# Attention steps of a Macaron block on Trainium2: a PSUM copy issued one step later on ScalarE, a reciprocal behind the maximum on VectorE

## The chip, the cores and the metric

The kernel runs on one core of one Trainium2 chip. The metric is the device time of one execution in microseconds (us); lower is better.

## The reference

A Macaron block on x of 2 batches, 1024 tokens and 128 channels, in float32: half a mixture-of-experts attention layer, a causal attention layer, and half a mixture-of-experts attention layer again. The change touches the middle one:

```python
q = (x @ Wq).reshape(b, n, 16, 64).transpose(0, 2, 1, 3) * 64 ** -0.5
kv = concatenate([null_kv, x @ Wkv], axis=1)          # one head of keys = values, 1 + 1024 rows
sim = einsum('bhid,bjd->bhij', q, kv)                 # causal mask, the null key always visible
out = einsum('bhij,bjd->bhid', softmax(sim), kv)
x = x + out.reshape(b, n, 1024) @ Wout                # x was layer-normalized on the way in
```

The layers ahead and behind (`ffn(0)`, `ffn(1)`) compute `x + 0.5 * ffn(layernorm(x))` with gated mixtures of four experts' weights; they aren't touched.

## The kernel before

The program of each engine is written out by hand, with semaphores between them. All three stages use all engines: `ffn(0)`, `attention()`, `ffn(1)`.

The attention stage handles 2 batches of 16 heads. Two heads make a pair (`pg` counts the 16 pairs), and a pair has 16 steps: `STEPS` holds for each step the query half (`qh`), the head of the pair (`hh`) and the tile of 128 queries (`qt`). Steps 0 to 3 and 4 to 7 are the two heads over the first four query tiles, 8 to 11 and 12 to 15 over the last four. Query tile `qt` sees 1 + 128 (qt + 1) keys, so a step has 129 to 513 keys up to step 7 and 641, 769, 897 or 1025 after it. For a step t:

- TensorE multiplies queries and keys into one of two PSUM regions (`a_score_tile`, lines 1320 to 1327). It waits for the exponential of step t - 2, which frees the region.
- VectorE takes the negated row maximum out of PSUM (`a_maximum`, L992).
- ScalarE writes exp(score - maximum) to one of 8 slots in SBUF and the row's sum, with a second short instruction that reads the sum out (`a_exps`, L677).
- VectorE takes the reciprocal of the sum (`a_recip`, L997), two steps later.
- GpSimd multiplies the probabilities by it (`normalize`, L590 for the null key's column `p0`, then L592 for the rest).
- TensorE transposes the probabilities, rows 0 to 63 into one PSUM bank and rows 64 to 127 into another, 2 (qt + 1) transposes (`a_transposes`, L1341). It is issued four steps later, ahead of the score product of that step, and waits for the multiply and for both copies of the step before, which free the banks.
- VectorE copies the first bank to SBUF (`a_evac`, L1003), ScalarE the second (`a_evac`, L683).

Between the steps TensorE issues the products of the pair before with the values (`a_values`, L1357, in steps 0, 1, 4, 5, 8 and 12), and two projections for the queries of the pair after (`queries`, L1303, in steps 3 and 6). Each projection is copied out of PSUM by ScalarE (`query_0`, L665) and VectorE (`query_1`, L986) in the step after. VectorE also takes the value products out (`o_evac`, L1008, in steps 2 and 13).

Each engine runs its list in order. What TensorE issues in step t is, in this order, the transposes of step t - 4, the score product of step t, and value products or a projection. The lists of ScalarE and VectorE are in the code below; ScalarE copies step t - 3 (`ACT_LAG`), VectorE step t - 4 (`A_LAG`).

At the turn between the batches (the first pair of the second batch) the null key's probabilities of the first batch are transposed by TensorE in steps 12 and 13 (`p0_transposes`, L1367), copied by ScalarE (`p0_evac`, L690), and then the output product runs in steps 13 and 14 (`outputs`, L1375 and L1376). During the first pair the second batch's normalization and keys are made (`second_batch`).

Of the kernel before, what the change touches and what calls it, by code (L numbers as in the profile page):

```python
# [16 lines left out]
def build(nc, x_in, a_wq, a_wkv, a_null, a_wout, f_wq, f_bq, f_wk, f_bk, f_wv, f_bv,  # L17
# [17 lines left out]
    KEYS = T + 1  # L35
    RING = 8
    A_LAG = 4
    ACT_LAG = 3
    MASKED = -1e30

    with ExitStack() as ctx:
# [117 lines left out]
        PV_BANK = 7  # L159
# [92 lines left out]
        NS = len(STEPS)  # L252
# [5 lines left out]
        P0_STEPS = (12, 13)  # L258
# [349 lines left out]
        def _(act):  # L608
# [3 lines left out]
            def norm_std(n, b):  # L612

                act.wait_ge(mv_ready, n + 1)
                nc.scalar.activation(rstd[:, b * NT:(b + 1) * NT], mean_var[:, b * NT:(b + 1) * NT, 1], ACT.Sqrt,
                                     bias=eps_col[:, 0:1]).then_inc(std_ready, 1)
# [6 lines left out]
            def norm_T(n, b, bank=0):  # L623
                for h in range(2):
                    norm_T_half(n, b, h, bank + h)
# [7 lines left out]
            def gate_exp(f):  # L633

                act.wait_ge(gexp_in, f + 1)
                nc.scalar.activation(g_s[:, 1, :], g_s[:, 0, :], ACT.Exp).then_inc(gexp_out, 1)
# [18 lines left out]
            def values_out(b):  # L655
                act.wait_ge(av_done, b + 1)
                nc.scalar.activation(av[:, b, :, :].rearrange("p t d -> p (t d)"), ps[:, PV_BANK, :], ACT.Copy).then_inc(av_ready, 1)
# [21 lines left out]
            def a_evac(pg, t):  # L679
                qh, hh, qt = STEPS[t]  # L680
                m, q0 = qt + 1, (qt % 4) * P + ROWS
                act.wait_ge(tr_done[1], NS * pg + t + 1)
                nc.scalar.activation(probs_T[qh][:, hh, 0:m, q0:q0 + ROWS],  # L683
                                     ps[:, T_BANK[1], 0:m * ROWS].rearrange("p (k q) -> p k q", q=ROWS), ACT.Copy).then_inc(evac_act, 1)

            def p0_evac(b, h, bank):
                act.wait_ge(p0T_done, 2 * b + h + 1)
                if b and h == 0:
                    act.wait_ge(ay_done, 2 * b)
                nc.scalar.activation(p0_T[:, h * HALF:(h + 1) * HALF], ps[0:AH, bank, :], ACT.Copy).then_inc(p0T_ready, 1)  # L690

            def attention():
                norm_std(B, 0)
                act.wait_ge(null_done, 1)
                nc.scalar.activation(null_out[:, :], ps[0:AH, Q_BANK, 0:C], ACT.Copy).then_inc(null_ready, 1)
                norm_T(B, 0, K_BANK)
                for h in range(2):
                    query_0(0, 0, h)
                values_out(0)

                def second_batch(pair, t):
                    if (pair, t) == (0, 3):
                        norm_std(B + 1, 1)
                    if (pair, t) in ((0, 7), (0, 9)):
                        norm_T_half(B + 1, 1, (t - 7) // 2, PV_BANK)
                    if (pair, t) == (0, 15):
                        values_out(1)

                def body(b, pl, switch, first, last):
                    for k in range(2):  # L710
                        pg = b * PAIRS + pl + k
                        turn = switch and k == 0
                        for t in range(NS):
                            if first:
                                second_batch(k, t)
                            if turn and t == P0_STEPS[-1]:
                                for h in range(2):
                                    p0_evac(b - 1, h, PV_BANK)
                            if t - 1 in Q_STEPS and not (last and k == 1):
                                query_0(pg + 1, (k + 1) % 2, Q_STEPS.index(t - 1))  # L720
                            if t >= ACT_LAG:
                                a_evac(pg, t - ACT_LAG)
                            elif not (first and k == 0):
                                a_evac(pg - 1, NS + t - ACT_LAG)
                            a_exps(pg, t)
                for b in range(B):
                    body(b, 0, b > 0, b == 0, False)
                    for i in range(1, PAIRS // 2 - 1):
                        body(b, i * 2, False, False, False)
                    body(b, PAIRS - 2, False, False, b == B - 1)  # L730
                for t in range(NS - ACT_LAG, NS):
                    a_evac(B * PAIRS - 1, t)

                norm_std(2 * B, 0)
                norm_T(2 * B, 0, 5)
                for h in range(2):
                    p0_evac(B - 1, h, 2 + h)
                hidden(B)
                gate_exp(B)
                split(B)  # L740
# [53 lines left out]
        def _(dve):  # L794
# [194 lines left out]
            def a_maximum(pg, t):  # L989

                dve.wait_ge(a_scores, NS * pg + t + 1)
                nc.vector.tensor_reduce(a_neg_max[:, t:t + 1], a_region(t), AX, ALU.max, negate=True).then_inc(a_max, 1)  # L992
# [6 lines left out]
            def a_evac(pg, t):  # L999
                qh, hh, qt = STEPS[t]  # L1000
                m, q0 = qt + 1, (qt % 4) * P
                dve.wait_ge(tr_done[0], NS * pg + t + 1)
                nc.vector.tensor_copy(probs_T[qh][:, hh, 0:m, q0:q0 + ROWS],  # L1003
                                      ps[:, T_BANK[0], 0:m * ROWS].rearrange("p (k q) -> p k q", q=ROWS)).then_inc(evac_dve, 1)
# [12 lines left out]
            def attention():  # L1017
                dve.sem_inc(pv_bank_free, 2)

                def second_batch(pair, t):  # L1020
                    if (pair, t) == (0, 2):
                        norm_stats(B + 1, 1)
                    if (pair, t) == (0, 4):
                        norm_apply(B + 1, 1)
                    if (pair, t) in ((0, 11), (0, 13)):
                        keys_in(1, (t - 11) // 2)

                def body(b, pl, switch, first, last):
                    for k in range(2):
                        pg = b * PAIRS + pl + k  # L1030
                        turn = switch and k == 0
                        before = (b - 1, PAIRS - 1) if turn else (b, pl + k - 1)
                        for t in range(NS):
                            if first:
                                second_batch(k, t)
                            if t >= A_LAG:
                                a_evac(pg, t - A_LAG)
                            elif not (first and k == 0):
                                a_evac(pg - 1, NS + t - A_LAG)
                            if t >= 2:  # L1040
                                a_recip(pg, t - 2)
                            elif not (first and k == 0):
                                a_recip(pg - 1, NS + t - 2)
                            a_maximum(pg, t)
                            if t - 1 == V0_STEPS[-1] and not (first and k == 0):
                                o_evac(pg - 1, before[1], 0)
                            if t - 1 in Q_STEPS and not (last and k == 1):
                                query_1(pg + 1, (k + 1) % 2, Q_STEPS.index(t - 1))
                            if t - 1 == (V1_TURN if turn else V1_STEPS)[-1] and not (first and k == 0):
                                o_evac(pg - 1, before[1], 1)  # L1050
                            if turn and t - 1 in Y_STEPS:
                                add_out(b - 1, Y_STEPS.index(t - 1), PV_BANK)
                for b in range(B):
                    body(b, 0, b > 0, b == 0, False)
                    for i in range(1, PAIRS // 2 - 1):
                        body(b, i * 2, False, False, False)
                    body(b, PAIRS - 2, False, False, b == B - 1)
                pg = B * PAIRS - 1
                for t in range(NS - 2, NS):
                    a_recip(pg, t)  # L1060
                o_evac(pg, PAIRS - 1, 0)
                for t in range(NS - A_LAG, NS):
                    a_evac(pg, t)

                norm(2 * B, 0)
                o_evac(pg, PAIRS - 1, 1)
                gating(B, 0)
                add_out(B - 1, 0, 0)
                project(B, 0)
                add_out(B - 1, 1, 1)  # L1070
# [480 lines left out]
```

## Time and profile before

| | |
|---|---|
| time, median of 3 runs | 1339.88 us (1339.11 to 1340.78) |
| the profiled execution: time | 1340.78 us |
| its span, first to last instruction | 1338.9 us |
| TensorE busy over the span | 1199.6 us (90%) |
| VectorE, ScalarE, GpSimd busy | 1075.2, 914.8, 337.0 us |
| mean granted TensorE clock | 0.959 of full speed |
| attention stage, first and last maximum start | 401.5 and 925.7 us |

Busy times are sums of instruction durations without overlap; starts are counted from the span's first instruction. An instruction of ScalarE or VectorE may start while the end of the one before it is still recorded, so the spacing of two starts is a little less than a duration. Steps are told apart in the trace by the size of the tiles: 129 elements for query tile 0, 257 for tile 1, and so on to 1025; a copy of query tile qt has 64 (qt + 1) elements.

### The profile page before, as it was taken

The page shows a single profiled execution, that of the slowest core. Times are in us where ns is not written, and L with a number is a line of the kernel's source. Part 1 is how long each engine was busy: PE and PEld are TensorE (multiplying, and loading weights), DVE is VectorE, ACT ScalarE, POOL GpSimd, SP SyncE. Part 2 cuts the span into 40 slices and gives each one's busy share as a digit, 9 for nine tenths or more (in the row PEclk, how much of TensorE's full clock was granted, in tenths as well). Part 3 has the DMA queues.
Part 4 walks back from the last instruction along what each step waited for, and adds up shares of the span by engine and source line. Part 5 has one row for each costly group of instructions (what it writes and reads, how often), then busy time and mean ns, then how long its engine had stood idle before and what let it go on. Part 6 is the DMA issues. An engine that isn't in the chain of part 4 may idle for free. (4 is left out here: it accounts for less than half of the span.)

```text
span 1338.9 us, 32622 instructions
## 1 busy us (share of the span) xinstructions
PE 1199.6 (90%) x10992; PEld 509.9 (38%) x10992; DVE 1075.2 (80%) x1745; ACT 914.8 (68%) x1943; POOL 337.0 (25%) x777
## 2 busy tenths in 40 slices
PE   4499999999978999999989999998959999999996
PEld 3122222222244555555565555554722222222222
DVE  6899999999976767766635776676488999999997
ACT  3189999988945666665635666565326999998894
POOL 4400000002003444444423444445220000000200
PEclk9689999999998999999999999999967999999998
DMA  3711222353110000000000000000242121245322
GB/s 98 225 45 47 63 54 69 78 92 80 45 44 19 19 20 19 20 19 19 19 19 19 19 19 19 19 17 2 72 118 72 55 65 52 56 91 96 76 49 63
DMA packets 53808, 70.03 MB, mean 52 GB/s; under 512 B 21264, under 2 KB 31440, under 8 KB 53712
## 3 DMA queue, kind: packets, MB, share of 16 engines
q1 hardware_dynamic: 53712, 68.75, 21.0%
q8 instruction: 60, 0.98, 0.3%
q14 instruction: 36, 0.29, 0.1%
HBM read 37.79 MB, written 22.54 MB: 45 GB/s over the span
## 5 line engine op out<-in xcount | busy, mean ns | idle before, releaser
L920 DVE TENSOR_REDUCE neg_max<-ps 128x1 f32<-128x1024 f32 x512 | 591.6, 1216 | 25.9 <-PE ps L1188 23.9
L756 ACT ACTIVATE arena<-ps 128x512 f32<-128x512 f32 x1024 | 545.4, 598 | 86.0 <-PE ps L1203 73.7
L1203 PE MATMUL ps<-arena 50*128 50x512 bf16 x1024 | 324.4, 389 | 15.4 <-ACT arena L756 9.9
L1219 PE MATMUL ps<-arena 128*32 128x256 f32 (+1 forms) x3584 | 317.1, 426 | 8.6 <-ACT arena L756 3.1
L1188 PE MATMUL ps<-arena 48*128 48x512 bf16 x1024 | 299.2, 398 | 15.0 <-DVE neg_max L920 14.0
L683 ACT ACTIVATE arena<-ps 128x64 f32<-128x64 f32 (+7 forms) x256 | 104.6, 409 | 194.3 <-PE ps L1341 193.4
L1003 DVE COPY arena<-ps 128x64 f32<-128x64 f32 (+7 forms) x256 | 116.0, 453 | 147.1 <-PE ps L1341 146.7
L992 DVE TENSOR_REDUCE a_neg_max<-ps 128x1 f32<-128x129 f32 (+7 forms) x256 | 192.0, 750 | 27.5 <-PE ps L1327 22.3
L677 ACT ACTIVATE arena<-ps,a_neg_max 128x129 f32<-128x129 f32 (+7 forms) x256 | 189.2, 739 | 29.8 <-DVE a_neg_max L992 29.4
L1320 PE MATMUL ps<-arena 64*128 64x321 f32 (+7 forms) x512 | 187.0, 444 | 19.9 <-ACT arena L677 14.6
L592 POOL TENSOR_SCALAR arena<-arena,a_rsum 128x128 f32<-128x128 f32 (+7 forms) x256 | 191.1, 747 | 0.0
L1322 PE MATMUL ps<-arena 64*128 64x128 f32 (+6 forms) x512 | 190.6, 453 | 0.0
L1203 PEld LDWEIGHTS ps<-arena 50*128 50x128 bf16 x1024 | 74.0, 94 | 296.4 <-ACT arena L756 270.4
L1341 PE MATMUL ps<-ident,arena 64*128 64x64 f32 x2304 | 128.5, 233 | 21.5 <-DVE arena L1003 12.2
L1357 PE MATMUL ps<-arena 128*64 128x512 f32 (+3 forms) x768 | 145.9, 503 | 1.3 <-DVE arena L1003 0.8
L512 POOL CAST max_parts<-neg_max 128x8 bf16<-128x8 f32 x64 | 12.1, 190 | 519.3 <-DVE neg_max L920 519.3
L1341 PEld LDWEIGHTS ps<-ident,arena 64*128 64x128 f32 x2304 | 98.2, 139 | 104.4 <-POOL arena L592 52.0
L1219 PEld LDWEIGHTS ps<-arena 128*32 128x32 f32 x3584 | 71.3, 108 | 166.4 <-issue 93.1
L590 POOL TENSOR_TENSOR p<-arena,a_rsum 128x1 f32 x256 | 48.5, 189 | 330.3 <-DVE a_rsum L997 329.0
L1320 PEld LDWEIGHTS ps<-arena 64*128 64x128 f32 x512 | 78.9, 193 | 32.8 <-ACT arena L677 24.1
L1322 PEld LDWEIGHTS ps<-arena 64*128 64x128 f32 x512 | 78.9, 193 | 0.0
L1188 PEld LDWEIGHTS ps<-arena 48*128 48x128 bf16 x1024 | 57.9, 95 | 35.5 <-DVE neg_max L920 26.0
(118 smaller groups left out, 881.5 us busy)
## 6 DMA issues: line engine op xcount, KB each, us to landing
arena<-stack_dram SPq DMA_DIRECT2D x128, 192.0 KB, 3.3
stack_dram<-arena SPq DMA_DIRECT2D x48, 256.0 KB, 3.7
o_dram<-arena SPq DMA_DIRECT2D x32, 256.0 KB, 2.1
arena<-arena SPq DMA_DIRECT2D x32, 256.0 KB, 3.4
arena<-o_dram SPq DMA_DIRECT2D x30, 256.0 KB, 4.2
arena<-max_dram SPq DMA_DIRECT2D x256, 1.0 KB
x<-in_L_attn_x SPq DMA_DIRECT2D x2, 512.0 KB, 4.8
max_dram<-max_T SPq DMA_DIRECT2D x64, 8.0 KB, 1.7
```

The lines of the kernel that those rows point to most:

```text
L592: nc.gpsimd.tensor_scalar(a_probs[:, t % RING, 1:n], a_probs[:, t % RING, 1:n], a_rsum[:, t:t + 1], 1.0, ALU.mult, ALU.mult).then_inc(a_no ...
L677: nc.scalar.activation(a_probs[:, t % RING, 0:n], a_region(t), ACT.Exp, bias=a_neg_max[:, t:t + 1], accum_out=a_sum[:, t:t + 1]).then_inc( ...
L756: nc.scalar.activation(probs[:, t, :], ps[:, EXP_BANK[t], :], ACT.Exp, scale=F_SCALE).then_inc(probs_ready, 1)
L920: nc.vector.tensor_reduce(neg_max[:, g, t:t + 1], ps[:, bank:bank + 2, :].rearrange("p a b -> p (a b)"), AX, ALU.max, negate=True).then_in ...
L992: nc.vector.tensor_reduce(a_neg_max[:, t:t + 1], a_region(t), AX, ALU.max, negate=True).then_inc(a_max, 1)
L1188: ins = nc.tensor.matmul(ps[:, bank + h, :], stack[rows, g, 0, t * P:(t + 1) * P], stack[rows, g, 1, h * HALF:(h + 1) * HALF], start=True, ...
L1203: ins = nc.tensor.matmul(ps[:, bank, :], stack[rows, g, 1, kt * P:(kt + 1) * P], stack[rows, g, 0, h * HALF:(h + 1) * HALF], start=True, s ...
L1219: ins = nc.tensor.matmul(ps[row:row + 32, PV_BANK, cols], v_unit[:, g, t // 2, :], probs[:, t, cols], start=j == 0 and c0 == 0 and g % 2 == 0,
L1320: nc.tensor.matmul(ps[:, mid, HALF - split + head:HALF], q_s[0:AD, par, hh, cols], k_f[0:AD, b, head:split], start=True, stop=True)
L1322: nc.tensor.matmul(ps[:, mid + 1, 0:n - split], q_s[AD:P, par, hh, cols], k_f[AD:P, b, split:n], start=True, stop=False)
L1341: ins = nc.tensor.transpose(ps[:, T_BANK[r], kt * ROWS:(kt + 1) * ROWS], a_probs[rows, t % RING, 1 + kt * P:1 + (kt + 1) * P], ident[rows, ...
L1357: ins = nc.tensor.matmul(ps[hh * AD:(hh + 1) * AD, PV_BANK, q0:HALF], av[:, b, kt, :], probs_T[qh][:, hh, kt, q0:HALF], start=kt == 0, sto ...
```

## The change

ScalarE's copy of the transposed probabilities runs four steps behind instead of three, so that in step t it copies step t - 4, and it is issued ahead of the query copy instead of behind it. The two copies of the null key's probabilities at the turn are issued in steps 13 and 14, one in each, instead of both in step 13. On VectorE the reciprocal of step t - 2 is issued behind the maximum of step t instead of ahead of it. Line numbers of the changed kernel are lower by one from here on.

```diff
-    ACT_LAG = 3
...
                         for t in range(NS):
                             if first:
                                 second_batch(k, t)
-                            if turn and t == P0_STEPS[-1]:
-                                for h in range(2):
-                                    p0_evac(b - 1, h, PV_BANK)
+                            if turn and t - 1 in P0_STEPS:
+                                p0_evac(b - 1, P0_STEPS.index(t - 1), PV_BANK)
+                            if t >= A_LAG:
+                                a_evac(pg, t - A_LAG)
+                            elif not (first and k == 0):
+                                a_evac(pg - 1, NS + t - A_LAG)
                             if t - 1 in Q_STEPS and not (last and k == 1):
                                 query_0(pg + 1, (k + 1) % 2, Q_STEPS.index(t - 1))
-                            if t >= ACT_LAG:
-                                a_evac(pg, t - ACT_LAG)
-                            elif not (first and k == 0):
-                                a_evac(pg - 1, NS + t - ACT_LAG)
                             a_exps(pg, t)
...
-                for t in range(NS - ACT_LAG, NS):
+                for t in range(NS - A_LAG, NS):
                     a_evac(B * PAIRS - 1, t)
...
                                 a_evac(pg - 1, NS + t - A_LAG)
+                            a_maximum(pg, t)
                             if t >= 2:
                                 a_recip(pg, t - 2)
                             elif not (first and k == 0):
                                 a_recip(pg - 1, NS + t - 2)
-                            a_maximum(pg, t)
```

## Rows read from the trace of the kernel before

**Rows 1.** Busy time of each engine in two stretches of the attention stage (from:to, length).

```profile
core 0: us, PE busy (x) PEld busy (x) DVE busy (x) ACT busy (x) POOL busy (x), PEclk, DMA share, GB/s
...
412.00:434.00 22.00, 19.00 (x154) 11.76 (x155) 13.14 (x32) 11.02 (x30) 8.12 (x18) 0.88 0.12 29
...
772.53:803.56 31.03, 29.02 (x297) 16.43 (x298) 21.80 (x53) 19.11 (x51) 14.53 (x33) 1.00 0.09 20
```

**Rows 2.** Waits of TensorE, 440 to 890 us: total, times, longest.

```profile
PE ps L1320 <- ACT arena L677: 12.5, 53, 0.4
PE ps L1341 <- issue: 7.6, 13, 0.6
...
PE ps L1375 <- ACT p_T L690: 0.7, 1, 0.7
```

**Rows 3.** TensorE in order of time: T4, S8, S9, S11, T9, S13, T11, S0.

```profile
787.89 0.28 PE L1341 MATMUL ps<-ident,arena 64*128 64x64 f32 x2
788.36 0.54 PE L1320 MATMUL ps<-arena 64*128 64x321 f32 x1 [0.19 <-ACT arena L677]
...
791.01 0.54 PE L1320 MATMUL ps<-arena 64*128 64x385 f32 x1
...
794.04 0.69 PE L1320 MATMUL ps<-arena 64*128 64x512 f32 x1 [0.25 <-ACT arena L677]
...
797.40 0.59 PE L1341 MATMUL ps<-ident,arena 64*128 64x64 f32 x12
797.85 0.59 PE L1320 MATMUL ps<-arena 64*128 64x385 f32 x1
...
801.08 0.71 PE L1341 MATMUL ps<-ident,arena 64*128 64x64 f32 x16 [0.59 <-issue]
...
803.55 0.24 PE L1320 MATMUL ps<-arena 64*128 64x1 f32 x1 [0.29 <-ACT arena L677]
```

**Rows 4.** ScalarE in order of time: X6, CA6, X9, CA7, X11, CA11, X14, CA12.

```profile
787.64 0.58 ACT L677 ACTIVATE arena<-ps,a_neg_max 128x385 f32<-128x385 f32 x1
...
792.19 0.33 ACT L683 ACTIVATE arena<-ps 128x192 f32<-128x192 f32 x1
793.00 0.90 ACT L677 ACTIVATE arena<-ps,a_neg_max 128x769 f32<-128x769 f32 x1 [0.47 <-DVE a_neg_max L992]
...
793.89 0.37 ACT L683 ACTIVATE arena<-ps 128x256 f32<-128x256 f32 x1
...
796.59 1.12 ACT L677 ACTIVATE arena<-ps,a_neg_max 128x1025 f32<-128x1025 f32 x1 [0.44 <-DVE a_neg_max L992]
...
801.82 0.60 ACT L683 ACTIVATE arena<-ps 128x512 f32<-128x512 f32 x1 [0.95 <-PE ps L1341]
802.32 1.00 ACT L677 ACTIVATE arena<-ps,a_neg_max 128x897 f32<-128x897 f32 x1
...
803.30 0.44 ACT L683 ACTIVATE arena<-ps 128x320 f32<-128x320 f32 x1
```

**Rows 5.** VectorE in order of time: M6, M9, M11, R11, M13, evacuation, CV10, M14.

```profile
785.88 0.56 DVE L992 TENSOR_REDUCE a_neg_max<-ps 128x1 f32<-128x385 f32 x1
...
792.00 0.96 DVE L992 TENSOR_REDUCE a_neg_max<-ps 128x1 f32<-128x769 f32 x1 [0.43 <-PE ps L1327]
...
795.33 1.22 DVE L992 TENSOR_REDUCE a_neg_max<-ps 128x1 f32<-128x1025 f32 x1 [0.34 <-PE ps L1327]
...
798.50 0.15 DVE L997 RECIPROCAL a_rsum<-a_sum 128x1 f32<-128x1 f32 x1
798.89 0.96 DVE L992 TENSOR_REDUCE a_neg_max<-ps 128x1 f32<-128x769 f32 x1 [0.24 <-PE ps L1327]
799.76 0.68 DVE L1008 TENSOR_SCALAR arena<-ps 128x512 f32<-128x512 f32 x1
800.36 0.61 DVE L1003 COPY arena<-ps 128x448 f32<-128x448 f32 x1
...
800.96 1.07 DVE L992 TENSOR_REDUCE a_neg_max<-ps 128x1 f32<-128x897 f32 x1
```

**Rows 6.** GpSimd's multiply of step 11.

```profile
799.07 1.12 POOL L592 TENSOR_SCALAR arena<-arena,a_rsum 128x1024 f32<-128x1024 f32 x1
```

## The prediction

> **What bounds the kernel now.** I read the trace in the order of the row groups. The diff touches the attention stage alone, so the first view is the busy time of one steady head pair of it (16 steps, 31.03 us): TensorE is busy 29.02 us, at a granted clock of 1.00 (the full level, 2.4 GHz); no other engine is above 21.80 [rows 1]. The stage is TensorE work with short holes: some 2 us a pair. The waits of TensorE over the stage say what ends the holes: mostly a score product waiting for an exponential, then transposes put down as "issue" [rows 2]. A whole steady pair, followed instruction by instruction, shows the order that makes them [rows 3 to 6]. I write S, M, X, R, N, T, CA and CV for the score product, the maximum, the exponential, the reciprocal, the GpSimd normalization, the transposes, and the PSUM copies of ScalarE and VectorE, each with its step number. S0 to S7 have at most 513 keys; S8 to S15 have 641 to 1025, and there the steps are tight.
>
> The waits in the code: S(t) needs X(t-2); X(t) needs M(t); T(t) needs N(t), CV(t-1) and CA(t-1); N(t) needs R(t). TensorE issues T(t-4), then S(t).
>
> **What the change does, part by part.** (a) ScalarE's copy moves one step: in step t it was CA(t-3) ahead of X(t), now it is CA(t-4) ahead of X(t). X(t) no longer waits for T(t-3), which TensorE issues only after S(t) and whatever value products follow it. In exchange CA(t-4), which T(t-3) needs, now stands behind X(t-1) on ScalarE, which needs M(t-1). So a new chain closes: S(t-1), M(t-1), X(t-1), CA(t-4), T(t-3), S(t+1). Before, T(t-3) was issued while M(t-1) and X(t-1) still ran, and only S(t+1) waited for X(t-1). (b) query_0 goes behind CA instead of ahead of it, in steps 4 and 7; there TensorE has long value or projection work, so I cost it at nothing (if uncovered, the swapped copies are of 64 and 256 columns, below 0.4 us a pair). (c) On VectorE R(t-2) moves behind M(t). M(t) mostly waits for S(t) with the engine idle, so R was free there; behind M it costs a slot (0.07 us), and N(t-2) starts a maximum later. Queued behind R are the value evacuation (L1008), the query copy and CV(t-3). (d) At the turn between the batches the second p0 copy moves behind X(13). No instruction and no DMA is added or removed.
>
> **The gain.** In step 8 the score product waited 0.19 us for X6 [rows 3]. X6 started at 787.64 though M6 ended at 785.88 + 0.56 = 786.44: it stood behind CA3 [rows 4, 5]. After, X6 is over before S8 is wanted. S8 then follows the two transposes of T4 at once. Twelve transposes are 0.59 long and S13 starts 0.45 after they do, so 0.14 to 0.17 overlaps; two are 0.28 long, so S8 follows by 0.11: 788.00 instead of 788.36. Gain 0.36; S9 is at 790.65.
>
> **The loss, walked from S9.** The handover from a copy's end to transposes is 0.11 where CV10 (800.36 + 0.61) frees T11 (801.08) [rows 3, 5]; ScalarE's copy to transposes is not shown as a wait, so I take 0.10, with 0.04 to 0.15 as bounds (0.04 is what an exponential waits after a maximum).
> - S9 to S11: S9 to M9 0.99; M9 0.96; 0.04; X9 to the next ScalarE start 0.89; CA6 0.33; 0.10; eight transposes 0.33 (0.45 for twelve, less four at (0.59 - 0.28)/10). Sum 3.64, S11 at 794.29, against 794.04 before.
> - S11 to S13: 1.29; M11 1.22; 0.04; X11 1.08 (X14's 0.98 and a tenth for its 128 more keys, as X14 over X9); CA8 0.44 (between 0.33 for 192 and 0.60 for 512 columns); 0.10; twelve transposes 0.45. Sum 4.62, S13 at 798.91, against 797.85.
> - S13 to the next S0: 1.04; M13 to the next VectorE start 0.87; R11 0.07; value evacuation 0.60; CV10 0.53; M14 1.07; 0.04; X14 to the next start 0.98; CA11 0.60; 0.10; ten transposes 0.39. Sum 6.29, S0 at 805.20, against 803.55 [rows 3 to 5].
>
> The GpSimd branch lies beside this: R11 at 798.91 + 1.04 + 0.87 = 800.82, the multiply 0.57 later (798.50 to 799.07), 1.12 long, T11 at 802.61; it is 1.53 later than the 801.08 of before, but its S15 and the copy CA11 are ready 0.8 before X14 lets ScalarE go [rows 5, 6]. So it only runs parallel, unless the ScalarE branch is shorter than I think. At step 3, T15 waits for an N of the same kind whose R now stands behind M1: an estimate of 0.1 from the spacing of 257-key work. From there to step 7 the value products cover everything. Net per pair: 1.65 + 0.10 = 1.75 us.
>
> [...]
>
> There are 16 pairs; the first has no value products and runs in part at the lower clock (0.88 over 412 to 434 us [rows 1]), so I leave its change at zero, within 2 us. 15 x 1.75 = 26.3. The turn: the output product waited 0.7 us for the p0 copy [rows 2]; it now waits for X(13) as well, whose copy is done 1.04 + 0.96 + 0.04 + 0.89 + 0.6 + 0.1 = 3.6 after S13's start; S13 and the small transposes fill 1.4 of these (an estimate from S13's 1.04), which leaves a wait of 2.2 instead of 0.7: 1.5 us. Together 27.8. What follows attention needs its result, so nothing takes this back. The profiled execution had 1340.8 us (span 1338.9), 0.9 above the median of the runs, so the sum is 1340.8 + 27.8 = 1368.6 on it and 1367.7 against the median of 1339.9.
>
> **Rivals.**
> - A, faster: the copy is covered. If T(t-3) is not late through CA(t-4), only the released exponentials count, and every hole goes: 31.03 - 29.02 = 2.0 us a pair, 16 pairs, 32 us, 1308 us. It decides if the chain from S9 to S11 is under 3.03 (794.04 - 791.01); the row durations add up to 3.64, so every handover and copy would have to vanish together. For it speaks only that most of TensorE's waits were for exponentials.
> - B, no change: the gain of 0.36 and the holes that exponentials end (12.5 us over the stage [rows 2]) pay for the chain; within 2.7 us of 1340. It needs the chain's excess of 2.0 a pair to shrink to about a fifth of itself, against rows.
> - C, half the loss: the ScalarE chain closes at one place instead of three (S11 to S13, the longest), so 4.62 - 3.81 = 0.8 a pair, less part of the gain, some 0.7 with the reciprocal's slot: 15 x 0.7 = 10.5 and the turn, 1352.
> - D, the clock: TensorE goes from 94% busy to 29.0 / 32.8 = 88%, with holes of up to 1.2 us in a row of steps. If the granted clock then fell to what the stretch 412 to 434 shows (0.88, where TensorE was busy 19.00 of 22.00, 86% [rows 1]), 29.0 us of work would take 33.0: 4 us a pair, 60 in all on top, 1428. Against it: that stretch follows cold and long waits. The Trainium skill (TensorE: Matmul & The Clock Gate, "A second HAM failure mode: psum-queue depth-cycling") tells of a kernel whose short idle times between groups of matmuls made the clock oscillate; no row of the steady pairs shows that so far.
>
> **Chances and range.** My forecast 0.78, A 0.05, B 0.04, C 0.08, D 0.05. Its own bounds: the three handovers of 0.10 at 0.04 to 0.15 give -0.18 to +0.15 a pair, the eleven spacings another 0.2 to 0.3 either way, first pair and turn 3 us: 1.3 to 2.2 a pair, 1358 to 1377. The range is 1350 to 1378: it takes in C as well, at 1352, and leaves out A, B and D (0.14). A measurement here tells no less than 0.2% (2.7 us) from no change: slower 0.90, the same 0.04, faster 0.06.
>
> **What would show it.** A steady pair of 32.8 us instead of 31.03, with unchanged durations and clock 1.00. The steps 0 to 8 a little faster or equal, 9 to 15 slower: S9 to S11 near 3.6, S11 to S13 near 4.6. S8 no longer waits for an exponential; TensorE's waits for exponentials (L677) nearly vanish, and transposes (L1341) wait instead for the ScalarE copy (L683) and for GpSimd (L592). X(t) of steps 3 to 8 starts right behind its maximum. Reciprocals stand behind the maxima. I am wrong if L1341's waits don't grow, if the pair is shorter than 31.0, or if the clock leaves 1.00.

## The result and the profile after

The changed kernel takes 1362.6 us (median of 4, 1358.2 to 1364.1) against 1339.5 us (median of 4): a ratio of 1.017, 95% interval 1.014 to 1.020. It is slower, by 23.1 us; 27.8 were forecast (1367.7 us). The profiled execution took 1363.0 us with a span of 1361.1.

The busy time of one steady pair, from one S8 to the next (columns as in [rows 1]):

```profile
771.21:803.80 32.59, 28.41 (x299) 15.97 (x300) 22.00 (x53) 19.38 (x51) 14.53 (x32) 1.00 0.08 19
```

The pair has grown from 31.03 to 32.59 us. Its instructions and the granted clock are those of [rows 1], and TensorE's recorded busy time is no longer than there (28.41 us against 29.02): the whole growth is idle time of TensorE. What it waits for (440 to 910 us; compare [rows 2]):

```profile
PE ps L1339 <- ACT arena L682: 33.8, 53, 1.0
PE ps L1339 <- POOL arena L591: 19.2, 26, 1.2
PE ps L1373 <- ACT p_T L689: 2.0, 1, 2.0
```

Its waits for exponentials are gone. In their place the transposes (L1339) wait for the ScalarE copy (L682) and for the GpSimd multiply (L591). The output product at the turn waits 2.0 us for the null key's copy instead of 0.7.

The same steps as in [rows 3], in order of time: T4, S8, S9, T7, S11, T9, S13, T11, T12, S0.

```profile
771.13 0.28 PE L1339 MATMUL ps<-ident,arena 64*128 64x64 f32 x2
771.21 0.49 PE L1318 MATMUL ps<-arena 64*128 64x321 f32 x1
...
773.84 0.54 PE L1318 MATMUL ps<-arena 64*128 64x385 f32 x1
...
777.18 0.46 PE L1339 MATMUL ps<-ident,arena 64*128 64x64 f32 x8 [1.03 <-ACT arena L682]
777.45 0.65 PE L1318 MATMUL ps<-arena 64*128 64x512 f32 x1
...
781.63 0.59 PE L1339 MATMUL ps<-ident,arena 64*128 64x64 f32 x12 [0.79 <-ACT arena L682]
782.02 0.54 PE L1318 MATMUL ps<-arena 64*128 64x385 f32 x1
...
785.67 0.71 PE L1339 MATMUL ps<-ident,arena 64*128 64x64 f32 x16 [1.16 <-POOL arena L591]
...
787.95 0.53 PE L1339 MATMUL ps<-ident,arena 64*128 64x64 f32 x10 [0.55 <-ACT arena L682]
788.28 0.22 PE L1318 MATMUL ps<-arena 64*128 64x1 f32 x1
```

S9 to S11 is 3.61 us (3.03 in [rows 3]), S11 to S13 4.57 (3.81), S13 to S0 6.26 (5.70): 14.44 instead of 12.54. The rest of the pair, S0 to S9, is 32.59 - 14.44 = 18.15 instead of 18.49.

ScalarE and VectorE at the first of these links (M9, X9, CA6) show the order that closes the loop:

```profile
775.82 0.90 ACT L676 ACTIVATE arena<-ps,a_neg_max 128x769 f32<-128x769 f32 x1 [1.12 <-DVE a_neg_max L990]
776.71 0.32 ACT L682 ACTIVATE arena<-ps 128x192 f32<-128x192 f32 x1
```

```profile
774.83 0.96 DVE L990 TENSOR_REDUCE a_neg_max<-ps 128x1 f32<-128x769 f32 x1 [0.50 <-PE ps L1325]
775.71 0.15 DVE L995 RECIPROCAL a_rsum<-a_sum 128x1 f32<-128x1 f32 x1
```

ScalarE stands idle for 1.12 us waiting for M9, with the copy CA6 queued behind X9 although its transposes (T6, 774.85 + 0.40) ended at 775.25. T7 starts 0.15 after the copy's end at 777.03. The reciprocal (step 7) waits behind M9 in the same way; in [rows 4, 5] the copy ran ahead of X9 and the reciprocal ahead of the maximum, in idle time.

GpSimd's multiply of step 11, which frees T11 at 785.67, 0.06 after its end:

```profile
784.49 1.12 POOL L591 TENSOR_SCALAR arena<-arena,a_rsum 128x1024 f32<-128x1024 f32 x1
```

### The profile page after: what moved, and what is told of

It is laid out like the page before. It is cut to its first block and busy times, and to the rows that moved or that the text cites. A ratio compares the mean times of both kernels' runs of the same rounds, so it can differ in the third digit from the quotient of the medians.

```text
span 1361.1 us, 32622 instructions
## 1 busy us (share of the span) xinstructions
PE 1189.3 (87%) x10992; PEld 504.4 (37%) x10992; DVE 1078.5 (79%) x1745; ACT 918.7 (67%) x1943; POOL 337.0 (25%) x777
## 5 line engine op out<-in xcount | busy, mean ns | idle before, releaser
L591 POOL TENSOR_SCALAR arena<-arena,a_rsum 128x128 f32<-128x128 f32 (+7 forms) x256 | 191.2, 747 | 0.0
L1339 PE MATMUL ps<-ident,arena 64*128 64x64 f32 x2304 | 127.7, 234 | 69.4 <-ACT arena L682 40.6
L1320 PE MATMUL ps<-arena 64*128 64x128 f32 (+6 forms) x512 | 185.2, 442 | 0.0
L1318 PE MATMUL ps<-arena 64*128 64x321 f32 (+7 forms) x512 | 182.0, 434 | 2.6 <-DVE x L968 1.4
L682 ACT ACTIVATE arena<-ps 128x64 f32<-128x64 f32 (+7 forms) x256 | 103.5, 404 | 82.3 <-PE ps L1339 82.3
L1339 PEld LDWEIGHTS ps<-ident,arena 64*128 64x128 f32 x2304 | 95.4, 139 | 158.3 <-POOL arena L591 112.9
```

Source lines behind the costliest of these rows:

```text
L591: nc.gpsimd.tensor_scalar(a_probs[:, t % RING, 1:n], a_probs[:, t % RING, 1:n], a_rsum[:, t:t + 1], 1.0, ALU.mult, ALU.mult).then_inc(a_no ...
L1318: nc.tensor.matmul(ps[:, mid, HALF - split + head:HALF], q_s[0:AD, par, hh, cols], k_f[0:AD, b, head:split], start=True, stop=True)
L1320: nc.tensor.matmul(ps[:, mid + 1, 0:n - split], q_s[AD:P, par, hh, cols], k_f[AD:P, b, split:n], start=True, stop=False)
L1339: ins = nc.tensor.transpose(ps[:, T_BANK[r], kt * ROWS:(kt + 1) * ROWS], a_probs[rows, t % RING, 1 + kt * P:1 + (kt + 1) * P], ident[rows, ...
```

## The experiments

The lengths of a steady pair below are the distance of two maxima of step 15. It repeats within 0.04 us over the pairs of a trace, except the first, the last and those next to the turn; in four traces, the kernel before's among them, one more pair is 0.1 us longer. It is a finer measure than the whole time, which scatters by some us between executions.

### The ScalarE part alone

```diff
-    ACT_LAG = 3
+    ACT_LAG = 4
...
-                            if t - 1 in Q_STEPS and not (last and k == 1):
-                                query_0(pg + 1, (k + 1) % 2, Q_STEPS.index(t - 1))
                             if t >= ACT_LAG:
                                 a_evac(pg, t - ACT_LAG)
                             elif not (first and k == 0):
                                 a_evac(pg - 1, NS + t - ACT_LAG)
+                            if t - 1 in Q_STEPS and not (last and k == 1):
+                                query_0(pg + 1, (k + 1) % 2, Q_STEPS.index(t - 1))
                             a_exps(pg, t)
```

> The ScalarE part alone: its copy runs four steps behind and ahead of the query copy; reciprocal and the turn as before. Theory 1 (two loops of nearly the same length, one through the ScalarE copy, one through the reciprocal and the GpSimd multiply; each by itself costs nearly the whole): a steady pair of about 32.5 us, time 1339.5 + 15 x 1.5 = about 1362, as the whole change; transposes wait for the ScalarE copy, hardly for GpSimd. Theory 2 (the costs add; most of the loss is ScalarE's, the reciprocal brings only its slot and one late multiply, 0.2 a pair): 1359 to 1361. Both are near each other here; the next kernel tells them apart.

Measured: 1361.5 us, ratio 1.015 (1.013 to 1.017). TensorE's waits, 440 to 910 us, and M15 of two pairs in a row:

```profile
PE ps L1341 <- ACT arena L683: 49.1, 65, 1.2
```

```profile
819.85 1.23 DVE L992 TENSOR_REDUCE a_neg_max<-ps 128x1 f32<-128x1025 f32 x1 [0.28 <-PE ps L1327]
...
852.36 1.23 DVE L992 TENSOR_REDUCE a_neg_max<-ps 128x1 f32<-128x1025 f32 x1 [0.28 <-PE ps L1327]
```

The pair is 32.51 us; GpSimd is no longer among what the transposes wait for. The ScalarE part by itself, the query copy's new place included, costs 1.48 of the 1.56 us.

### The VectorE part alone

```diff
+                            a_maximum(pg, t)
                             if t >= 2:
                                 a_recip(pg, t - 2)
                             elif not (first and k == 0):
                                 a_recip(pg - 1, NS + t - 2)
-                            a_maximum(pg, t)
```

> The VectorE part alone: the reciprocal behind the maximum, everything else as before. Theory 1: the loop of two steps is score product, maximum, reciprocal, multiply, transposes, score product; from the rows of before S9 to S11 is 0.99 + 0.88 + 0.57 + 0.69 + 0.10 + 0.33 = 3.56, S11 to S13 1.29 + 1.15 + 0.57 + 0.91 + 0.10 + 0.45 = 4.47, S13 to S15 1.04 + 0.87 + 0.57 + 1.12 + 0.10 + 0.52 = 4.22, S15 to S0 2.0: 14.25 instead of 12.54, a pair of about 32.7 us and a time of 1339.5 + 15 x 1.7 = about 1365, though nothing is moved on ScalarE; transposes wait for GpSimd. Theory 2 (as my prediction had it, GpSimd's branch only runs beside the other): 0.07 to 0.3 us a pair, 1341 to 1344.

Measured: 1361.3 us, ratio 1.016 (1.013 to 1.018).

```profile
PE ps L1341 <- POOL arena L592: 39.6, 81, 0.9
PE ps L1320 <- ACT arena L677: 5.9, 28, 0.4
```

```profile
816.72 1.22 DVE L992 TENSOR_REDUCE a_neg_max<-ps 128x1 f32<-128x1025 f32 x1 [0.35 <-PE ps L1327]
...
849.25 1.22 DVE L992 TENSOR_REDUCE a_neg_max<-ps 128x1 f32<-128x1025 f32 x1 [0.35 <-PE ps L1327]
```

The pair is 32.53 us (32.7 were expected, and 1365 us). Moving an instruction of 0.15 us behind another costs 1.50 us a pair, as much as the ScalarE part, with ScalarE's list untouched. Theory 2, that the reciprocal brings little, falls.

The two costs don't add (1.48 + 1.50 against 1.56 together): the two loops, one through the copy and one through reciprocal and multiply, run side by side from a score product to the next but one. The score products of one steady pair show which of them sets the time. These are S9, S11, S13 and S0 of the kernel with the ScalarE part:

```profile
773.82 0.54 PE L1320 MATMUL ps<-arena 64*128 64x385 f32 x1
777.42 0.65 PE L1320 MATMUL ps<-arena 64*128 64x512 f32 x1
782.00 0.54 PE L1320 MATMUL ps<-arena 64*128 64x385 f32 x1
788.26 0.22 PE L1320 MATMUL ps<-arena 64*128 64x1 f32 x1
```

And of the kernel with the VectorE part:

```profile
770.95 0.54 PE L1320 MATMUL ps<-arena 64*128 64x385 f32 x1
774.44 0.65 PE L1320 MATMUL ps<-arena 64*128 64x512 f32 x1
778.79 0.54 PE L1320 MATMUL ps<-arena 64*128 64x385 f32 x1
784.91 0.24 PE L1320 MATMUL ps<-arena 64*128 64x1 f32 x1
```

The lengths between such starts in us, with those of the two kernels of [rows 3] and of the result, and of two kernels from further below:

| kernel | S9 to S11 | S11 to S13 | S13 to S0 | S9 to S0 | S0 to S9 | pair |
|---|---|---|---|---|---|---|
| before | 3.03 | 3.81 | 5.70 | 12.54 | 18.49 | 31.03 |
| ScalarE part | 3.60 | 4.58 | 6.26 | 14.44 | 18.07 | 32.51 |
| VectorE part | 3.49 | 4.35 | 6.12 | 13.96 | 18.57 | 32.53 |
| whole change | 3.61 | 4.57 | 6.26 | 14.44 | 18.15 | 32.59 |
| ScalarE part, small copy | 3.50 | 4.36 | 5.89 | 13.75 | 18.03 | 31.78 |
| whole change, small copy | 3.50 | 4.37 | 5.89 | 13.76 | 18.32 | 32.08 |

From S9 to S0 the copy's loop is the longer at every link, and the whole change takes just its time. The two parts cost the same by themselves only because the ScalarE part also gives back 0.42 us from S0 to S9, where S8 no longer waits for an exponential (1.90 - 0.42), and the VectorE part gives back nothing there (1.42 + 0.08).

### The whole change, with the turn as before

```diff
-                            if turn and t - 1 in P0_STEPS:
-                                p0_evac(b - 1, P0_STEPS.index(t - 1), PV_BANK)
+                            if turn and t == P0_STEPS[-1]:
+                                for h in range(2):
+                                    p0_evac(b - 1, h, PV_BANK)
```

> The whole change, but at the turn between the batches both copies of the null key's probabilities stay in step 13. My prediction put the split at 1.5 us, once: so this kernel is 1.3 to 1.5 us faster than the changed kernel, about 1361, and the output product's wait for the copy is back at about 0.7 us from 2.0. The rival: the wait moves elsewhere at the turn and the time is that of the changed kernel within 0.5 us. The time by itself hardly resolves it; the wait in the profile does.

Measured: 1360.9 us, ratio 1.016 (1.014 to 1.018), a steady pair of 32.59 us.

```profile
PE ps L1374 <- ACT p_T L689: 0.7, 1, 0.7
```

The wait at the turn is back at 0.7 us: 1.3 us, once. The medians are 1.7 us apart, which is inside their scatter, so the wait and not the time shows it. The parts can't be swapped the other way (the split turn with a copy three steps behind): ScalarE would wait for transposes behind an output product that waits for ScalarE. This wasn't run.

### Smaller copies and smaller multiplies

Three kernels shorten one link of a loop. In the first two ScalarE copies 64 columns of each tile, in the third GpSimd normalizes 128 keys of each tile; the rest of the probabilities is left as it is, so their results are not the reference's. The kernel before wasn't run with a small copy or a small multiply; what these would gain there is not known.

```diff
-                nc.scalar.activation(probs_T[qh][:, hh, 0:m, q0:q0 + ROWS],
-                                     ps[:, T_BANK[1], 0:m * ROWS].rearrange(...), ACT.Copy)
+                nc.scalar.activation(probs_T[qh][:, hh, 0:1, q0:q0 + ROWS],
+                                     ps[:, T_BANK[1], 0:ROWS].rearrange(...), ACT.Copy)
```

```diff
-                nc.gpsimd.tensor_scalar(a_probs[:, t % RING, 1:n], a_probs[:, t % RING, 1:n], ...)
+                nc.gpsimd.tensor_scalar(a_probs[:, t % RING, 1:1 + P], a_probs[:, t % RING, 1:1 + P], ...)
```

The whole change with the small copy:

> The whole change, but ScalarE copies only the first 64 columns in every step, so part of the probabilities of every tile is not copied; its copy takes 0.22 us instead of 0.33 to 0.60. Theory 1 (two loops of nearly the same length): the three copies in the ScalarE loop give 0.11 + 0.22 + 0.38 = 0.7 us less there, but the GpSimd loop of about 14.2 us from S9 to S0 takes over, so little is won: 0.2 to 0.4 us a pair, 1357 to 1360. Theory 2 (ScalarE's loop alone sets the time): the whole 0.7 us, 1351 to 1353.

Measured: 1354.3 us, ratio 1.010 (1.008 to 1.012), a pair of 32.08 us. The profile puts all waits of the transposes down to GpSimd now:

```profile
PE ps L1339 <- POOL arena L591: 45.6, 82, 1.0
```

For T10, T11 and T15 that is so: they start 0.05 to 0.06 us after the multiply's end. T7, T9 and T12 start 0.09 to 0.10 us after a multiply's end and 0.14 to 0.15 after a ScalarE copy's; the latter is what such a copy takes to hand over, so there the copy's loop ends no earlier than the multiply's.

The ScalarE part alone with the small copy:

> The ScalarE part alone, and ScalarE copies only the first 64 columns of each step (the rest of the probabilities isn't copied). With the reciprocal as before there is no GpSimd loop to take over, so both theories expect the 0.7 us a pair of the shorter copies: a pair of about 31.9 us, time about 1351 to 1353, still slower than before, since the order (copy behind exponential) and not the copy's length makes most of the loop. Rival: if the waits come from the copy's length, all of the loss goes, 1340 or less.

Measured: 1347.3 us, ratio 1.004 (1.003 to 1.006), a pair of 31.78 us. The same edit gives 0.73 us a pair here (32.51 to 31.78) and 0.51 in the whole change (32.59 to 32.08; 0.2 to 0.4 were expected). The table above shows where the difference lies: from S9 to S0 the edit gives 0.69 here and 0.68 there, so the other loop holds T11 there, but it doesn't lengthen that stretch; Theory 1 expected that it would. From S0 to S9 it gives 0.04 here and loses 0.17 there; part of this is T15, which waits 0.46 us for its multiply instead of 0.38. And 0.75 us a pair remain although the copy takes only 0.22 us: that is the order, the copy behind the exponential, not its length. The two whole times are 2.7 and 3.7 us under the ranges expected of them.

The VectorE part alone with the small multiply:

> The VectorE part alone, and GpSimd normalizes only the first 128 keys of each step (the other probabilities stay as they are); its multiply takes 0.37 us instead of up to 1.12. Theory 1: the loop through reciprocal and multiply shrinks by 0.3 to 0.75 us at each of its passes, some 1.6 us from S9 to S0, and is no longer the longest: a pair of 31.0 to 31.4 us, time 1340 to 1346. Rival (the reciprocal-only kernel is slow for VectorE's own order, the slot behind the maximum, not for what GpSimd does with it): no change against the reciprocal-only kernel.

Measured: 1343.1 us, ratio 1.001 (1.000 to 1.002), a pair of 31.18 us. Of the 1.50 us a pair that the moved reciprocal cost, 1.35 are gone when GpSimd's part is short. So the loss is in what follows the reciprocal, not in VectorE's own slot.

### The later copy only where it is covered

If the loop explains the loss, a later copy should pay in the steps where long value products lie between the transposes and the score product. `act_lag` is 4 in steps 4 to 8 and 3 elsewhere; step 4 copies nothing, step 9 two. The query copy stays ahead of the copy of probabilities.

```diff
+        def act_lag(t):
+            return ACT_LAG + (4 <= t <= 8)
...
-                            if t >= ACT_LAG:
-                                a_evac(pg, t - ACT_LAG)
-                            elif not (first and k == 0):
-                                a_evac(pg - 1, NS + t - ACT_LAG)
+                            for u in range(t - act_lag(t - 1), t - act_lag(t) + 1):
+                                if u >= 0:
+                                    a_evac(pg, u)
+                                elif not (first and k == 0):
+                                    a_evac(pg - 1, NS + u)
```

> The kernel before, with ScalarE's copy four steps behind in steps 4 to 8 only (step 4 copies nothing, step 9 copies two). Theory: there the exponentials stood behind transposes that lie behind value products, and S8 and S10 waited for them, while the new loop through the copy is covered by the same value products; in steps 9 to 0 the order of before stays, so no loss. Gain 0.2 to 0.36 us a pair: a pair of 30.7 to 30.8 us, time 1335 to 1336 (ratio 0.997). Rival (the later copy costs wherever it is made): slower than before, 1342 or more.

Measured: 1336.4 us, ratio 0.996 (0.995 to 0.998), a pair of 30.78 us. The later copy that costs 1.5 us a pair when made in every step gains 0.25 when made in these. What is left at the end of the pair is T11. Its own row, the multiply of step 11 and CV10:

```profile
797.22 0.71 PE L1346 MATMUL ps<-ident,arena 64*128 64x64 f32 x16 [0.90 <-POOL arena L596]
```

```profile
795.18 1.12 POOL L596 TENSOR_SCALAR arena<-arena,a_rsum 128x1024 f32<-128x1024 f32 x1
```

```profile
796.50 0.61 DVE L1008 COPY arena<-ps 128x448 f32<-128x448 f32 x1
```

The profile names GpSimd, but its multiply ended at 796.30, 0.92 us before T11. CV10 ended at 797.11, 0.11 us before it: T11 waited for VectorE's copy.

### T11: the value evacuation ahead of step 13's copy

In [rows 5] the evacuation of a value product (L1008, 0.68 us) lies between M13 and CV10, and T11 waits for CV10. Its product is ready before step 13 begins. The edit issues it at the head of step 13 (at the turn, of step 10):

```diff
                         for t in range(NS):
                             if first:
                                 second_batch(k, t)
+                            if t - 1 == (V1_TURN if turn else V1_STEPS)[-1] and not (first and k == 0):
+                                o_evac(pg - 1, before[1], 1)
                             if t >= A_LAG:
                                 a_evac(pg, t - A_LAG)
...
-                            if t - 1 == (V1_TURN if turn else V1_STEPS)[-1] and not (first and k == 0):
-                                o_evac(pg - 1, before[1], 1)
```

Together with the late copy in steps 4 to 8:

> The kernel before, with the ScalarE copy four steps behind in steps 4 to 8, and VectorE's evacuation of the last value product issued at the head of step 13 (ahead of the copy of step 9) instead of behind M13, where VectorE idled 0.27 us for transposes and 0.24 us for the score product, while behind M13 it delayed the copy of step 10 and so T11 by about 0.6 us. Theory: a pair 0.5 us shorter on top of the copy's 0.3, 30.2 us, time 1327 to 1330. Rival: the earlier evacuation delays the copy of step 9 and T10 by as much as it wins for T11; then it is as the kernel with the late copy alone, about 1335.

Measured: 1329.2 us, ratio 0.991 (0.989 to 0.993), a pair of 30.20 us. By itself, on the kernel before:

> The kernel before with one change: VectorE's evacuation of the last value product at the head of step 13 instead of behind M13. If its gain and the late copy's add (they act at different steps: 13 to 15 and 8 to 10), the pair is 31.03 - (30.77 - 30.20) = 30.46 us, time about 1331 to 1333. The rival, that it needs the late copy (which lets X8 and so the tight steps start earlier): a pair of 30.7 or more, 1335 or more.

Measured: 1331.5 us, ratio 0.994 (0.992 to 0.995), a pair of 30.46 us. The two gains add to 0.01 us: 0.25 and 0.57 make 0.82, and 31.03 - 30.20 is 0.83.

### The query copy behind the copy of probabilities

The last part of the change, on top of both:

```diff
-                            if t - 1 in Q_STEPS and not (last and k == 1):
-                                query_0(pg + 1, (k + 1) % 2, Q_STEPS.index(t - 1))
                             for u in range(t - act_lag(t - 1), t - act_lag(t) + 1):
...
+                            if t - 1 in Q_STEPS and not (last and k == 1):
+                                query_0(pg + 1, (k + 1) % 2, Q_STEPS.index(t - 1))
                             a_exps(pg, t)
```

> The kernel with the late copy in steps 4 to 8 and the early evacuation, and ScalarE's query copy issued behind the copy of probabilities in steps 4 and 7, as the changed kernel has it. My prediction costed this part of the change at nothing. So the pair stays at 30.20 us within 0.1, time 1328 to 1330. Rival: in step 7 the query copy ahead of the probabilities' copy keeps T4 and S8 waiting (or the other way round), 0.1 to 0.5 us a pair either way, 1321 to 1337.

Measured: 1324.4 us, ratio 0.987 (0.986 to 0.988): the fastest of all, 1.3% ahead of the kernel before. M15 of two pairs in a row:

```profile
821.02 1.22 DVE L997 TENSOR_REDUCE a_neg_max<-ps 128x1 f32<-128x1025 f32 x1
...
851.08 1.22 DVE L997 TENSOR_REDUCE a_neg_max<-ps 128x1 f32<-128x1025 f32 x1
```

The pair is 30.06 us, 0.15 shorter. The transposes that waited for the ScalarE copy in the steady pairs of the late-copy kernels (the first row, from the kernel with the early evacuation) wait for it no more there (the second, from this one):

```profile
PE ps L1346 <- ACT arena L687: 3.0, 15, 0.6
```

```profile
PE ps L1346 <- ACT arena L687: 0.6, 1, 0.6
```

Those were T4, once a pair, whose bank the copy CA3 frees; the rival of the expectation is borne out. The 0.15 us a pair are 2.4 us of the 4.8 by which the medians differ; how much of the rest is scatter is open. In the profiled executions the pair with the turn differs by 1.75 us (55.08 and 53.33), of which 1.58 is a stretch of the output product at the granted clock of 0.81 in the one and 1.00 in the other.

## Why the prediction was right, and where it was off

- **The closed loop through the ScalarE copy** was right in its place and size. Expected and measured for the three links: 3.64 and 3.61, 4.62 and 4.57, 6.29 and 6.26 us. Two errors inside cancel: the handover from ScalarE's copy to the transposes is 0.14 to 0.15 us, not 0.10, and a score product follows transposes that had to wait 0.06 us sooner than I took (0.27 for eight, 0.39 for twelve).
- **The gain at S8**: S8 follows T4 by 0.08 and waits for no exponential, as expected. With the other side of it, T15's longer wait (0.38 instead of 0.29), S0 to S9 is 0.34 us shorter; 0.26 were expected.
- **The GpSimd branch** was the step that failed in its weight. I wrote that it only runs parallel, with 0.8 us to spare, and costed the reciprocal at its slot of 0.07 us. That holds beside the copy's loop: from S9 to S0 the whole change takes the 14.44 us of the ScalarE part. But T11 itself waits for the multiply (1.16 us), and I didn't walk the branch from S9 by itself. Alone it makes the pair 32.53 us. The sum came out right since the loops don't add; a reader who had taken from it that undoing the ScalarE part would give the loss back would have been wrong.
- **The turn**: the wait costs 1.3 us instead of 1.5, once.
- **The query copy at nothing** was off: in the fastest kernel it is worth 0.15 us a pair. In the changed kernel itself it wasn't measured apart.
- **The size**: 27.8 us were forecast and 23.1 measured. The term that was too large is the 1.75 us a pair: the steady pair grew by 1.56 (1.90 of loss where 2.01 were added up, 0.34 of gain where 0.26 were), which is 3 us less over the 15. The rest can be read from the two profiled executions, whose spans are 22.2 us apart. From first to last maximum (401.54 and 925.66 us before, 400.84 and 949.44 after) attention grew by 24.5. In this, with a pair taken from its first maximum to the next pair's, the first one, left at zero, was 0.6 us shorter, and the one with the turn grew by 2.7 where 1.75 + 1.5 were forecast; 1.6 of the 2.7 are a lower granted clock in its output product, shown at the end. The stages around attention, which the change doesn't touch, were 2.3 us shorter, for which no reason is known.
- **The rivals.** A (faster) and B (no change) needed links shorter than their durations and fall with them. C (one link) falls: all three are there. D: the granted clock of the steady pairs stays at 1.00, the full level, though TensorE is busy 28.41 of 32.59 us, 87%, nearly the share (86%) of the stretch at 0.88 in [rows 1]. The idle times here are at most 1.2 us long. The Trainium skill (TensorE: Matmul & The Clock Gate, "A second HAM failure mode: psum-queue depth-cycling") tells of a kernel whose clock went up and down with short idle times between groups of matmuls; those of the steady pairs here did not bring the clock down.

## What to carry to other kernels

Before an instruction is moved behind another on an in-order engine, ask what the other waits for: the moved one now inherits that wait, and so does everything that waits for it. A copy or a tiny reciprocal in an idle slot ahead of a waiting instruction costs nothing, behind it it can close a loop over all engines. Two loops side by side hide each other: walk each by itself. Judge a move step by step, since the same delay can gain where long independent work covers it and lose where it doesn't.

## What the runs showed of the hardware

The handovers between engines differ: from the end of a ScalarE copy to the transposes it frees 0.14 to 0.15 us, from a VectorE copy 0.10 to 0.11, from the GpSimd multiply 0.05 to 0.06 where nothing else ends with it. The length of a steady pair mostly repeats within 0.04 us in a trace, while whole times of the changed kernel range over 5.9 us. The pair that holds the turn is where profiled executions differ most: 55.6 us before, 58.3 us in the changed kernel and 53.8 with only its copies put back, of which the waits explain 1.3. In the stretch 680 to 710 us the granted clock was 0.89 in the changed kernel and 1.00 with the copies put back:

```profile
680.00:710.00 30.00, 24.68 (x194) 18.03 (x190) 12.08 (x26) 10.15 (x24) 6.82 (x15) 0.89 0.08 20
```

```profile
680.00:710.00 30.00, 25.73 (x227) 19.12 (x226) 12.41 (x26) 10.89 (x26) 7.68 (x16) 1.00 0.09 21
```

The fall lies in the output product. From the start of the first to the start of the fourth of its groups of 16 matmuls the changed kernel takes 10.33 us at a clock of 0.67. The whole change with the small copy takes 7.19 us at 1.00 for the same work, and so does the kernel with the copies put back (692.94 to 700.13). The first two:

```profile
694.18:704.51 10.33, 10.33 (x55) 9.30 (x55) 0.00 (x0) 0.00 (x0) 0.06 (x1) 0.67 0.00 0
```

```profile
690.26:697.45 7.19, 7.19 (x55) 6.47 (x55) 0.00 (x0) 0.00 (x0) 0.07 (x1) 1.00 0.00 0
```

These 3.1 us and the 1.3 of the wait are the whole difference between 58.3 and 53.8. Ahead of the product both kernels had waited 2.0 us for the null key's copy, and TensorE had been busy 6.23 and 6.45 of the last 10 us. So the wait alone doesn't bring the clock down, and the kernel before, which waits 0.7 us there, shows 0.81 over the same work (683.23 to 692.00). What makes it fall in some executions stays open.
